# Local-attention tower: the queries' l2 norm as the scale of the exponential and a factor of its maximum

## The chip, the cores and the metric

The kernel runs on one core of one Trainium2 chip, in float32 throughout. Its time is the device time of one execution in microseconds; of the kernel before it is 5338.76 us, the median of three runs. The engines are TensorE (PE), VectorE (DVE), ScalarE (ACT), GpSimd (POOL) and SyncE (SP), which issues the transfers.

## What is computed

Two sequences of 1024 tokens pass an embedding, an attention block, a tower of six layers of local attention with feed-forward part, and a second layer with a gated scan and a mixture of experts. The change lies in the tower alone. Its attention, cut to what matters (16 heads of 64, windows of 64 rows that see themselves and the window before):

```python
def l2norm(t):
    return t / jnp.maximum(jnp.linalg.norm(t, axis=-1, keepdims=True), 1e-12)
...
q = l2norm(q) * qs
k = l2norm(k) * ksc
...
q = q * cos * scale + rotate_half(q) * sin * scale
k = k * cos * inv + rotate_half(k) * sin * inv
...
sim = jnp.einsum('bhwie,bhwje->bhwij', bq, bk2) * QK_SCALE
sim = jnp.where(mask, -jnp.finfo(sim.dtype).max, sim)
attn = jax.nn.softmax(sim, -1)
out = jnp.einsum('bhwij,bhwje->bhwie', attn, bv2)
```

Rotation and the gains are linear in q and k, so the factor one over the norm can be put on after them. A row of scores belongs to one query and one head, and so has one such factor.

## The kernel before

The tower is `local_tower`. Its unit of work is 128 rows of one of the two sequences in one layer: 6 layers x 8 tiles x 2 sequences, 96 units, k = 2u + b. Each engine runs its own hand-written row of steps, `slot(end, mid, front, ahead)`, once for each slot: the front steps (A) of unit k + 1, the middle steps (B) of unit k and the end steps (C) of unit k - 1 lie mixed in one slot. Inside an engine the order is as written; between engines only counting semaphores order the work (`PER_UNIT` says how many increments a unit makes on each, `nth` turns that into the value to wait for). A loop body holds two slots, for b = 0 and b = 1.

What a unit goes through:
- Front: TensorE projects to q, k and v in six matmul groups; ScalarE copies q and k to `raw` and their squares to `turn_s` (`keep_qk`, L1320 and L1321). VectorE sums the squares of 16 heads into `ss` (`sum_squares`, L1441, L1443) for each half (0 queries, 1 keys), multiplies by the cosine (L1451) and adds the sine part (L1459), which GpSimd makes (`turn`, L1603). Behind that, in the same function, GpSimd raises `ss` to the power -1/2 into `rn` (L1608): one number for each row, half and head.
- Middle: VectorE multiplies queries and keys by `rn` (`normalize`, L1467). TensorE transposes them (`turn_T`, L1146) and makes scores of 8 heads at a time (`scores`). VectorE adds the mask (L1425) and takes the maximum over 128 columns, negated, into `minus_max` (`largest`, L1433), for r = 0, 1 and e = 0, 1: four heads each. ScalarE takes the exponential, 16 instructions of 128x128, each followed by the reading of its accumulator, the row's sum (`exp`, L1350). VectorE takes the reciprocal of the sums and multiplies the probabilities by it (`scale_probs`, L1473, L1475), and only then TensorE transposes them (`probs_T`, L1183), ScalarE copies them (L1359), and TensorE weighs the values (`weigh`).
- End: output projection, residual (L1484), layer norm (L1494 to L1506; `keep_yT` is L1371), and the feed-forward part: VectorE adds biases (`keep_gate` L1514, `keep_up` L1522), ScalarE takes the Gelu (L1377), VectorE multiplies the two halves (`gated`, L1530), TensorE transposes (`ff_T`, L1260) and contracts; VectorE adds the result (L1536).

VectorE's row in a slot: both normalizations, residual and statistics, mask r = 0, norm, maxima r = 0, mask r = 1, maxima r = 1, squares of the next queries, gate 0, division r = 0, gate 1, cosine, up 0 and 1, division r = 1, squares of the next keys, gated 0 and 1, sine, cosine, sine, output.

GpSimd's row: window of keys moved (L1595), two small steps of the layer norm, then `turn` for queries and for keys. Its power for a half of the next unit waits until the unit before has no more use for `rn`: for the semaphore `turned`, which the normalization increments.

Of the kernel before, what the change touches and what calls it, by code (L numbers as in the profile page):

```python
# [21 lines left out]
ALU = mybir.AluOpType  # L22
ACT = mybir.ActivationFunctionType
AX = mybir.AxisListType.X
P = 128


def tower_consts(TILES):
    import numpy as np
    P, HD, WIN = 128, 64, 64  # L30
    T = TILES * P
    f32 = np.float32
    half = np.arange(0, HD, 2, dtype=f32)
    inv_freq = (f32(1.0) / np.power(f32(10000.0), half / f32(HD))).astype(f32)
    t = np.arange(T, dtype=f32)
    freqs = t[:, None] * inv_freq[None, :]
    freqs = np.concatenate([freqs, freqs], -1)
    base = (half + f32(0.4 * HD)) / f32(1.4 * HD)
    power = (t - T // 2) / f32(WIN // 2)
    scale = np.power(base[None, :], power[:, None]).astype(f32)  # L40
    scale = np.concatenate([scale, scale], -1)
    inv = (f32(1.0) / scale).astype(f32)
    sign = np.where(np.arange(HD) < HD // 2, -1.0, 1.0).astype(f32)
    cos, sin = np.cos(freqs), np.sin(freqs) * sign
    QK_SCALE = 8.0
    trig = np.stack([np.stack([cos * scale * QK_SCALE, sin * scale * QK_SCALE], 1), np.stack([cos * inv, sin * inv], 1)], 1)
    trig = trig.reshape(TILES, P, 4 * HD).astype(f32)
    i = np.arange(P)[:, None] % WIN
    c = np.arange(2 * WIN)[None, :]
    ok = (i <= c) & (c <= i + WIN)  # L50
    mask = np.repeat(np.where(ok, 0.0, -1e30)[None], TILES, 0)
    mask[0, :WIN, :WIN] = -1e30
    keep = np.ones((TILES, P, 1))
    keep[TILES - 1] = 0.0
    band = np.concatenate([mask, keep], -1).astype(f32)
    ident = np.eye(P, dtype=f32)
    shift = np.zeros((2, P, P), f32)
    shift[0, np.arange(P - 1), np.arange(1, P)] = 1.0
    shift[1, P - 1, 0] = 1.0
    return ident, trig, band, shift  # L60
# [733 lines left out]
def local_tower(nc, ident_dram, trig_dram, band_dram, shift_dram, h_dram, scale_dram, wqkv_dram, wo_dram,  # L794
# [6 lines left out]
    HD, WIN = 64, 64  # L801
    INNER = QKV // 3
    HEADS = INNER // HD
# [3 lines left out]
    TILES = (ROWS - 1) // P  # L807
# [5 lines left out]
    QUADS = PAIRS // 2  # L813
# [11 lines left out]
    with ExitStack() as ctx:  # L825
        ctx.enter_context(nc.cleanup_on_exit())
        def sb(name, shape):
            return ctx.enter_context(nc.sbuf_tensor("lt_" + name, shape, F32))
# [4 lines left out]
        def sem(name):  # L833
            return nc.alloc_semaphore("lt_" + name)
# [31 lines left out]
        turn_c = sb("turn_c", [P, 2, HEADS, HD])  # L866
        turn_s = sb("turn_s", [P, 2, HEADS, HD])
        ss = sb("ss", [P, 2, HEADS])
        rn = sb("rn", [P, 2, HEADS])
        sm = sb("sm", [P, 2, 2, QUADS, SEEN])  # L870
        minus_max = sb("minus_max", [P, 2, 2, QUADS])
# [27 lines left out]

        PER_UNIT = dict(  # L900
            xT_full=1, xT_kept=1, even_full=3, odd_full=3, even_kept=3, odd_kept=3,
            squares_summed=2, ss_ready=2, turn_s_ready=2, rn_ready=2, c_turned=2, added=2, turned=2, k_moved=1,
            turn_T_full=4, turn_T_kept=4, s0_full=2, s1_full=2, s0_drained=2, s1_drained=2, mx_ready=4, probs_ready=2,
            probs_T_full=4, probs_kept=4, rec_ready=2, scaled=2, weighed=2, oT_kept=2,
            projected=1, x1_added=1, shifted=1, stats_ready=2, mv_ready=1, ve_ready=1, rstd_ready=1, normed=1,
# [2 lines left out]
        s = {n: sem(n) for n in PER_UNIT}  # L908
# [5 lines left out]
        def nth(name, k, pos=0):  # L914

            return PER_UNIT[name] * (k + 2) + pos + 1
# [4 lines left out]
        def real(unit):  # L921
            u, b = unit
            return not isinstance(u, int) or 0 <= u < ITERS
# [16 lines left out]
        def only(unit):  # L940
            def run(f, *a):
                if real(unit):
                    f(*unit, *a)
            return run
# [161 lines left out]
        def _(pe):  # L1106
# [21 lines left out]

            def turn_T(u, b, g):
                k = 2 * u + b  # L1130
                if g % 2 == 0:
                    pe.wait_ge(s["turned"], nth("turned", k, g // 2))
                if g < 2:
                    pe.wait_ge(s["fT_kept"], nth("fT_kept", k - 2, g))
                    bank = p_bank[g]
                else:
                    if g == 2:
                        pe.wait_ge(s["out_added"], nth("out_added", k - 2))
                    if g == 3:
                        pe.wait_ge(s["xT_kept"], nth("xT_kept", k + 1) if real(((k + 1) // 2 if isinstance(u, int) else u, 0))  # L1140
                                   else nth("xT_kept", k))
                    pe.wait_ge(s[f"s{g - 2}_drained"], nth(f"s{g - 2}_drained", k - 1, 1))
                    bank = s_bank[g - 2]
                for i in range(4):
                    pair = 4 * (g % 2) + i
                    last = nc.tensor.transpose(bank[:, i * P:(i + 1) * P],  # L1146
                                               turn_c[:, g // 2, 2 * pair:2 * pair + 2, :].rearrange("p a d -> p (a d)"),
                                               ident[:, :])
                last.then_inc(s["turn_T_full"], 1)
# [158 lines left out]
        def _(act):  # L1308
# [37 lines left out]
            def exp(u, b, r, e):  # L1346
                act.wait_ge(s["mx_ready"], nth("mx_ready", 2 * u + b, 2 * r + e))
                for i in range(QUADS):
                    tile = sm[:, r, e, i, :]
                    last = nc.scalar.activation(tile, tile, ACT.Exp, bias=minus_max[:, r, e, i:i + 1],  # L1350
                                                accum_out=total[:, r, e, i:i + 1])
                if e == 1:
                    last.then_inc(s["probs_ready"], 1)
# [63 lines left out]
        def _(dve):  # L1417
# [11 lines left out]
            def largest(u, b, r):  # L1429
                k = 2 * u + b  # L1430
                for e in range(2):
                    dve.wait_ge(s[f"s{e}_drained"], nth(f"s{e}_drained", k, r))
                    nc.vector.reduce_max(minus_max[:, r, e, :], sm[:, r, e, :, :], AX, negate=True)\  # L1433
                        .then_inc(s["mx_ready"], 1)

            def sum_squares(u, b, half):
# [22 lines left out]
                nc.vector.tensor_tensor(turn_c[:, half, :, :], turn_c[:, half, :, :], turn_s[:, half, :, :], ALU.add)\  # L1459
                    .then_inc(s["added"], 1)  # L1460

            def normalize(u, b, half):
                k = 2 * u + b
                both = turn_c[:, half, :, :]
                dve.wait_ge(s["added"], nth("added", k, half))
                dve.wait_ge(s["rn_ready"], nth("rn_ready", k, half))
                nc.vector.tensor_tensor(both, both, rn[:, half, :].unsqueeze(2).to_broadcast([P, HEADS, HD]), ALU.mult)\  # L1467
                    .then_inc(s["turned"], 1)

            def scale_probs(u, b, r):  # L1470
# [67 lines left out]

            def slot(end, mid, front, ahead):
                C, B, A = only(end), only(mid), only(front)  # L1540
                B(normalize, 0)
                B(normalize, 1)
                C(add_residual)
                C(own_stats)
                C(shifted_stats)
                B(mask_scores, 0)
                C(norm)
                B(largest, 0)
                B(mask_scores, 1)
                B(largest, 1)  # L1550
                A(sum_squares, 0)
                C(keep_gate, 0)
                B(scale_probs, 0)
                C(keep_gate, 1)
                A(turn_cosine, 0)
                C(keep_up, 0)
                C(keep_up, 1)
                B(scale_probs, 1)
                A(sum_squares, 1)
                C(gated, 0)  # L1560
                C(gated, 1)
                A(add_sine, 0)
                A(turn_cosine, 1)
                A(add_sine, 1)
                C(output)
# [6 lines left out]
            nc.vector.memset(ff[:, :], 0.0)  # L1572
            nc.vector.memset(w2[:, FC - 1, :], 0.0).then_inc(consts_set, 1)
            slots(dve, slot)

        @block.gpsimd
        def _(pool):
# [19 lines left out]
            def turn(u, b, half):  # L1597
                k = 2 * u + b
                H2 = HD // 2
                pool.wait_ge(rot_ready, u + 2)  # L1600
                pool.wait_ge(s["ss_ready"], nth("ss_ready", k, half))
                for first, other in ((0, H2), (H2, 0)):
                    last = nc.gpsimd.tensor_tensor(  # L1603
                        turn_s[:, half, :, first:first + H2], raw[b][:, half, :, other:other + H2],
                        rot_s[:, half, first:first + H2].unsqueeze(1).to_broadcast([P, HEADS, H2]), ALU.mult)
                last.then_inc(s["turn_s_ready"], 1)
                pool.wait_ge(s["turned"], nth("turned", k - 1, half))
                nc.gpsimd.tensor_tensor(rn[:, half, :], ss[:, half, :], minus_half[:, :], ALU.pow)\  # L1608
                    .then_inc(s["rn_ready"], 1)

# [1042 lines left out]
```

## Time and profile before

| | us |
|---|---|
| runs of the kernel | 5336.25, 5338.76, 5342.21 |
| the profiled execution | 5336.15 |
| its span on the core | 5333.9 |
| PE busy (share of the span) | 4687.3 (88%) |
| DVE busy | 3533.2 (66%) |
| ACT busy | 2744.4 (51%) |
| POOL busy | 1864.0 (35%) |

The shares are averages over stages with different limits. The page divides the span in 40 equal slices of 133 us, which show where the tower is, and lists the groups of instructions with the idle time ahead of each. The order of the work inside a slot, and what ends each wait, is read from the timeline.

### The profile page before, as it was taken

The page shows a single profiled execution, that of the slowest core. Times are in us where ns is not written, and L with a number is a line of the kernel's source. Part 1 is how long each engine was busy: PE and PEld are TensorE (multiplying, and loading weights), DVE is VectorE, ACT ScalarE, POOL GpSimd, SP SyncE. Part 2 cuts the span into 40 slices and gives each one's busy share as a digit, 9 for nine tenths or more (in the row PEclk, how much of TensorE's full clock was granted, in tenths as well). Part 3 has the DMA queues.
Part 4 walks back from the last instruction along what each step waited for, and adds up shares of the span by engine and source line. Part 5 has one row for each costly group of instructions (what it writes and reads, how often), then busy time and mean ns, then how long its engine had stood idle before and what let it go on. Part 6 is the DMA issues. An engine that isn't in the chain of part 4 may idle for free. (4 is left out here: it accounts for less than half of the span.)

```text
span 5333.9 us, 99239 instructions
## 1 busy us (share of the span) xinstructions
PE 4687.3 (88%) x31792; PEld 3261.1 (61%) x31792; DVE 3533.2 (66%) x6096; ACT 2744.4 (51%) x7318; POOL 1864.0 (35%) x1348
## 2 busy tenths in 40 slices
PE   4699999599999999999999999999999958885999
PEld 2477777466666666666666666666666646664566
DVE  4566666477777777777777777777777756665222
ACT  1233333266666666666666666666666633332222
POOL 1000000154454555544544455555444523332000
PEclk8899999799999999999999999999999989897999
DMA  0000000311112111211121112111111120000000
GB/s 16 0 17 12 12 12 12 125 30 30 30 38 76 30 29 28 81 29 30 30 84 30 30 30 84 30 30 30 57 29 30 29 96 12 12 12 21 5 6 6
DMA packets 139150, 177.81 MB, mean 33 GB/s; under 512 B 27047, under 2 KB 116762, under 8 KB 137180
## 3 DMA queue, kind: packets, MB, share of 16 engines
q1 hardware_dynamic: 138332, 176.68, 11.3%
q0 software_dynamic: 768, 0.53, 0.0%
q8 instruction: 23, 0.38, 0.0%
q14 instruction: 27, 0.22, 0.0%
HBM read 99.01 MB, written 20.99 MB: 22 GB/s over the span
## 5 line engine op out<-in xcount | busy, mean ns | idle before, releaser
L1108 PE MATMUL lt_a<-lt_wqkv,lt_xsT 128*128 (+1 forms) x2304 | 1107.4, 604 | 1.3 <-ACT lt_xsT L1312 1.3
L1603 POOL TENSOR_TENSOR lt_turn_s<-lt_raw,lt_rot_s 128x512 f32<-128x512 f32 x384 | 570.7, 1508 | 794.5 <-DVE lt_ss L1443 794.5
L1608 POOL TENSOR_TENSOR lt_rn<-lt_ss,lt_minus_half 128x16 f32<-128x16 f32 x192 | 746.0, 3885 | 0.0
L1108 PEld LDWEIGHTS lt_a<-lt_wqkv,lt_xsT 128*128 128x128 f32 x2304 | 408.9, 191 | 329.4 <-issue 296.4
L1350 ACT ACTIVATE lt_sm<-lt_sm,lt_minus_max 128x128 f32<-128x128 f32 x1536 | 593.1, 391 | 0.6
L1320 ACT ACTIVATE lt_raw<-lt_a 128x512 f32<-128x512 f32 x384 | 227.5, 592 | 624.5 <-PE lt_a L1108 624.5
L1108 PE MATMUL lt_o<-lt_w,lt_yT 128*128 128x341 f32 x1536 | 474.7, 452 | 1.8 <-ACT lt_yT L1371 1.8
L621 ACT ACTIVATE ma_probs<-ma_s,ma_bias 128x128 f32<-128x128 f32 (+7 forms) x256 | 189.8, 741 | 412.2 <-DVE ma_bias L568 412.2
L1108 PEld LDWEIGHTS lt_o<-lt_w,lt_yT 128*128 128x128 f32 x1536 | 284.8, 191 | 161.3 <-issue 46.6
L508 PE MATMUL ma_s<-kT_all,ma_qz 128*128 (+3 forms) x768 | 324.8, 534 | 37.8 <-ACT ma_probs L621 28.7
L1108 PE MATMUL lt_o<-lt_wo,lt_oT 128*128 128x256 f32 x1536 | 347.2, 379 | 0.0
L1623 POOL TENSOR_TENSOR lt_rstd<-lt_ve,lt_minus_half 128x1 f32<-128x1 f32 x96 | 52.8, 550 | 839.4 <-DVE lt_ve L1499 839.4
L1459 DVE TENSOR_TENSOR lt_turn_c<-lt_turn_c,lt_turn_s 128x1024 f32<-128x1024 f32 x192 | 335.1, 1745 | 8.7 <-POOL lt_turn_s L1603 5.4
L1108 PEld LDWEIGHTS lt_o<-lt_wo,lt_oT 128*128 128x128 f32 x1536 | 291.8, 190 | 79.8 <-issue 45.0
L1183 PEld LDWEIGHTS lt_p<-lt_ident,lt_sm 128*128 128x128 f32 x1536 | 172.0, 141 | 250.6 <-issue 171.5
L1183 PE MATMUL lt_p<-lt_ident,lt_sm 128*128 128x128 f32 x1536 | 204.3, 276 | 121.4 <-DVE lt_sm L1475 121.4
L1350 ACT ACTIVATION_READ_ACCUMULATOR lt_sm<-lt_sm,lt_minus_max 128x1 f32 x1536 | 293.6, 191 | 0.0
L1475 DVE TENSOR_TENSOR lt_sm<-lt_sm,lt_rec 128x1024 f32<-128x1024 f32 x192 | 283.4, 1476 | 6.6
L535 PEld LDWEIGHTS ma_o<-v_all,ma_pT 128*128 128x128 f32 x2304 | 278.1, 192 | 5.7 <-issue 4.6
L535 PE MATMUL ma_o<-v_all,ma_pT 128*128 (+1 forms) x2304 | 277.3, 255 | 0.0
L1108 PE MATMUL lt_s<-lt_w,lt_fT 128*128 128x256 f32 x1152 | 274.3, 388 | 0.5 <-ACT lt_fT L1382 0.5
L774 POOL TENSOR_TENSOR mo_rstd<-mo_ve,mo_minus_half 128x1 f32<-128x1 f32 x16 | 8.4, 552 | 748.2 <-DVE mo_ve L760 748.2
(257 smaller groups left out, 9799.0 us busy)
## 6 DMA issues: line engine op xcount, KB each, us to landing
lt_v_back<-lt_v SPq DMA_DIRECT2D x192, 256.0 KB, 3.3
lt_wqkv<-in_ffn_wqkv SPq DMA_DIRECT2D x6, 3072.0 KB, 13.9
lt_xs<-tower_rows SPq DMA_DIRECT2D x192, 64.0 KB, 1.8
lt_x<-tower_rows SPq DMA_DIRECT2D x96, 128.0 KB, 2.0
tower_rows<-lt_out_tile SPq DMA_DIRECT2D x96, 128.0 KB, 1.7
ma_qz<-qT_all SPq DMA_DIRECT2D x64, 128.0 KB, 2.2
lt_w<-in_ffn_w SPq DMA_DIRECT2D x6, 1364.0 KB
lt_trig<-in_trig SPq DMA_DIRECT2D x48, 128.0 KB, 2.1
```

Source lines behind the costliest of these rows:

```text
L508: last = nc.tensor.matmul(s_bank[e][:, first:first + n], qz[e][:, qt * P:(qt + 1) * P], kT_all[:, bass.ds(within(it), 1), first:first + n] ...
L535: last = nc.tensor.matmul(o_bank[step % 2][:, e * VD:(e + 1) * VD], pT[g % 4][:, a, :], v_all[:, bass.ds(within(it), 1), kt, e * VD:(e + 1 ...
L621: nc.scalar.activation(probs[e][:, 0:(qt + 1) * P], s_bank[e][:, 0:(qt + 1) * P], ACT.Exp, bias=bias[e][:, :], scale=SCALE).then_inc(exp_d ...
L1108: return nc.tensor.matmul(out, lhsT, rhs, start=start, stop=stop)
L1183: last = nc.tensor.transpose(p_bank[g % 2][:, h * P:(h + 1) * P], sm[:, g // 2, e, i, :], ident[:, :])
L1320: nc.scalar.activation(raw[b][:, half, heads, :].rearrange("p h d -> p (h d)"), a_bank[j][:, :], ACT.Copy)
L1350: last = nc.scalar.activation(tile, tile, ACT.Exp, bias=minus_max[:, r, e, i:i + 1], accum_out=total[:, r, e, i:i + 1])
L1459: nc.vector.tensor_tensor(turn_c[:, half, :, :], turn_c[:, half, :, :], turn_s[:, half, :, :], ALU.add)\
L1475: nc.vector.tensor_tensor(sm[:, r, :, :, :], sm[:, r, :, :, :], rec[:, r, :, :].unsqueeze(3).to_broadcast([P, 2, QUADS, SEEN]), ALU.mult)\
L1603: last = nc.gpsimd.tensor_tensor(turn_s[:, half, :, first:first + H2], raw[b][:, half, :, other:other + H2], rot_s[:, half, first:first + ...
L1608: nc.gpsimd.tensor_tensor(rn[:, half, :], ss[:, half, :], minus_half[:, :], ALU.pow)\
L1623: nc.gpsimd.tensor_tensor(rstd[:, :], ve[:, :], minus_half[:, 0:1], ALU.pow).then_inc(s["rstd_ready"], 1)
```

## The change

The queries are no longer multiplied by `rn`. Scores and maxima are then those of unnormalized queries, with the keys normalized. The row's factor comes in later: the negated maximum is multiplied by it (four multiplications of 128x4 a unit, `rn` read with a stride of two heads), and the exponential takes it as its scale, a 128x1 operand from memory, beside its bias. The mask's constant is -1e22 for -1e30, as it is now multiplied too. The probabilities are divided by their sums ahead of the transposes, as before.

TensorE's transposes of the queries wait for `added` (the rotation) and those of the keys for `turned`, which has one increment a unit. A new semaphore `mx_found` stands between each maximum and its multiplication. GpSimd's power for the queries now waits until the sixteenth exponential of the unit before is done.

```diff
-            squares_summed=2, ss_ready=2, turn_s_ready=2, rn_ready=2, c_turned=2, added=2, turned=2, k_moved=1,
+            squares_summed=2, ss_ready=2, turn_s_ready=2, rn_ready=2, c_turned=2, added=2, turned=1, k_moved=1, mx_found=4,
...
             def turn_T(u, b, g):
                 k = 2 * u + b
-                if g % 2 == 0:
-                    pe.wait_ge(s["turned"], nth("turned", k, g // 2))
+                if g == 0:
+                    pe.wait_ge(s["added"], nth("added", k, 0))
+                elif g == 2:
+                    pe.wait_ge(s["turned"], nth("turned", k))
...
                 for i in range(QUADS):
-                    tile = sm[:, r, e, i, :]
+                    tile, head = sm[:, r, e, i, :], 2 * (QUADS * r + i) + e
                     last = nc.scalar.activation(tile, tile, ACT.Exp, bias=minus_max[:, r, e, i:i + 1],
+                                                scale=rn[:, 0, head:head + 1],
                                                 accum_out=total[:, r, e, i:i + 1])
...
                     nc.vector.reduce_max(minus_max[:, r, e, :], sm[:, r, e, :, :], AX, negate=True)\
+                        .then_inc(s["mx_found"], 1)
+                dve.wait_ge(s["rn_ready"], nth("rn_ready", k, 0))
+                for e in range(2):
+                    dve.wait_ge(s["mx_found"], nth("mx_found", k, 2 * r + e))
+                    nc.vector.tensor_tensor(minus_max[:, r, e, :], minus_max[:, r, e, :],
+                                            rn[:, 0, 2 * QUADS * r + e:2 * QUADS * (r + 1):2], ALU.mult)\
                         .then_inc(s["mx_ready"], 1)
...
-                B(normalize, 0)
-                B(normalize, 1)
+                B(normalize_k)
...
-                pool.wait_ge(s["turned"], nth("turned", k - 1, half))
+                if half == 0:
+                    pool.wait_ge(s["probs_ready"], nth("probs_ready", k - 1, 1))
+                else:
+                    pool.wait_ge(s["turned"], nth("turned", k - 1))
```

`normalize_k` is `normalize` for the keys alone.

## Rows read from the trace of the kernel before

**Rows 1.** Sums in a stretch: busy us (instructions) PE PEld DVE ACT POOL, PEclk, DMA.

```profile
2000.00:2500.00 500.00, 461.90 (x3562) 312.82 (x3560) 376.62 (x534) 326.38 (x908) 247.79 (x168) 1.00 0.15 43
```

**Rows 2.** List of waits: total us, times, longest.

```profile
PE lt_p L1260 <- DVE lt_ff L1530: 131.8, 95, 1.5
...
PE lt_p L1183 <- DVE lt_sm L1475: 121.4, 97, 3.8
```

**Rows 3.** Groups by line: busy us, mean ns | idle before. ScalarE's table load at the exponentials.

```profile
L1350 ACT ACT_TABLE_LOAD x49 | 62.9, 1283 | 0.9
```

**Rows 4.** Timeline, a loading slot: start, length in us, engine, line [idle before].

```profile
2404.07 2.35 DVE L1467 TENSOR_TENSOR lt_turn_c<-lt_turn_c,lt_rn 128x1024 f32<-128x1024 f32 x2
2408.82 0.42 DVE L1484 TENSOR_TENSOR lt_x<-lt_o,lt_x 128x256 f32<-128x256 f32 x1 [2.41 <-PE lt_o L1108]
...
2418.22 1.26 DVE L1433 TENSOR_REDUCE lt_minus_max<-lt_sm 128x4 f32<-128x512 f32 x2
2419.40 1.20 DVE L1441 TENSOR_REDUCE lt_ss<-lt_turn_s 128x16 f32<-128x1024 f32 x1
...
2422.49 0.20 DVE L1473 RECIPROCAL lt_rec<-lt_total 128x8 f32<-128x8 f32 x1 [1.23 <-ACT lt_sm L1350]
2422.72 1.74 DVE L1475 TENSOR_TENSOR lt_sm<-lt_sm,lt_rec 128x1024 f32<-128x1024 f32 x1
...
2424.59 1.09 PE L1183 MATMUL lt_p<-lt_ident,lt_sm 128*128 128x128 f32 x8 [1.81 <-DVE lt_sm L1475]
...
2428.67 1.23 DVE L1475 TENSOR_TENSOR lt_sm<-lt_sm,lt_rec 128x1024 f32<-128x1024 f32 x1
...
2431.14 2.00 DVE L1530 TENSOR_TENSOR lt_ff<-lt_ff,lt_gate 128x341 f32<-128x341 f32 x2
```

**Rows 5.** Timeline, the plain slot after it, from the squares to the reciprocal.

```profile
2454.10 1.21 DVE L1441 TENSOR_REDUCE lt_ss<-lt_turn_s 128x16 f32<-128x1024 f32 x1
2455.34 0.17 DVE L1443 TENSOR_SCALAR lt_ss<-lt_ss 128x16 f32<-128x16 f32 x1
...
2455.45 0.19 ACT L1350 ACTIVATION_READ_ACCUMULATOR lt_sm<-lt_sm,lt_minus_max 128x1 f32 x1
...
2455.57 0.51 DVE L1514 TENSOR_TENSOR lt_gate<-lt_o,lt_b 128x341 f32<-128x341 f32 x1
2456.00 0.19 DVE L1473 RECIPROCAL lt_rec<-lt_total 128x8 f32<-128x8 f32 x1
```

**Rows 6.** Groups by line and shape: ScalarE's 128x128 instructions, mean ns.

```profile
L1350 ACT ACTIVATE lt_sm<-lt_sm,lt_minus_max 128x128 f32<-128x128 f32 x1536 | 593.1, 391 | 0.6
...
L1371 ACT ACTIVATE lt_yT<-lt_p,lt_lnb,lt_lng 128x128 f32<-128x128 f32 x192 | 77.4, 453 | 52.2 <-PE lt_p L1231 48.7 <-DMA lt_w<-in_ffn_w 3.5
...
L1966 ACT ACTIVATE ga_gated<-ga_bank 128x128 f32<-128x128 f32 x64 | 16.8, 278 | 215.1 <-PE ga_bank L1798 215.1
```

**Rows 7.** Views of single lines: steps of VectorE's sequencer (DVEq), ns, where.

```profile
L1512 DVEq FUSED_REGOPS  x1: 90/90/90, 2455.3 to 2455.3; - x1
...
L1513 DVEq ALU_OP  x1: 40/40/40, 2455.5 to 2455.5; - x1
...
L1439 DVEq FUSED_REGOPS  x1: 81/81/81, 2453.0 to 2453.0; - x1
...
L1442 DVEq FUSED_REGOPS  x1: 53/53/53, 2453.4 to 2453.4; - x1
...
L1440 DVEq EVENT_SEMAPHORE  x1: 49/49/49, 2418.5 to 2418.5; - x1
```

**Rows 8.** Timeline of GpSimd and ScalarE in the loading slot.

```profile
2420.89 2.48 POOL L1603 TENSOR_TENSOR lt_turn_s<-lt_raw,lt_rot_s 128x512 f32<-128x512 f32 x2 [5.38 <-DVE lt_ss L1443]
2423.34 3.91 POOL L1608 TENSOR_TENSOR lt_rn<-lt_ss,lt_minus_half 128x16 f32<-128x16 f32 x1
...
2426.39 1.06 ACT L1359 ACTIVATE lt_pT<-lt_p 128x512 f32<-128x512 f32 x2
...
2431.31 2.96 POOL L1603 TENSOR_TENSOR lt_turn_s<-lt_raw,lt_rot_s 128x512 f32<-128x512 f32 x2 [4.06 <-DVE lt_ss L1443]
```

More of the change, by code:

```diff
@@ L50, in tower_consts @@
     ok = (i <= c) & (c <= i + WIN)
-    mask = np.repeat(np.where(ok, 0.0, -1e30)[None], TILES, 0)
-    mask[0, :WIN, :WIN] = -1e30
+    mask = np.repeat(np.where(ok, 0.0, -1e22)[None], TILES, 0)
+    mask[0, :WIN, :WIN] = -1e22
     keep = np.ones((TILES, P, 1))
@@ L1460, in add_sine, with normalize_k @@
                     .then_inc(s["added"], 1)
-            def normalize(u, b, half):
+            def normalize_k(u, b):
                 k = 2 * u + b
[L1464 to L1467, printed above, removed]
+                keys = turn_c[:, 1, :, :]
+                dve.wait_ge(s["added"], nth("added", k, 1))
+                dve.wait_ge(s["rn_ready"], nth("rn_ready", k, 1))
+                nc.vector.tensor_tensor(keys, keys, rn[:, 1, :].unsqueeze(2).to_broadcast([P, HEADS, HD]), ALU.mult)\
                     .then_inc(s["turned"], 1)
```

## The prediction, made before the changed kernel was run

> **What bounds the kernel now.** I read the sums by stretches first, for how full the engines are inside the tower and at what clock: in 500 us out of its middle TensorE is busy for 462 at its whole clock, 2.4 GHz, VectorE for 377, ScalarE for 326, GpSimd for 248 [rows 1]. Then the list of waits, for what TensorE still waits for there: once in nearly every slot (97 times, 1.25 us) it stands ahead of the transposes of the probabilities until VectorE has divided them, and once (95 times, 1.39 us) ahead of the transposes of the feed-forward part until VectorE has made the second gated half [rows 2]. Everything else in a slot TensorE does back to back. So a slot is TensorE's work plus these two waits, and both end on VectorE. Last the timelines of two neighbouring slots. They are of two kinds, 48 of each: in one ("loading") ScalarE loads its table in front of the exponentials (49 loads on that line), in the other ("plain") it has done so at the slot's start [rows 3].
>
> In the loading slot VectorE idles 1.23 us until the first eight exponentials are there, and TensorE idles 1.81 us in all [rows 4]. In the plain slot VectorE takes the reciprocal straight behind its own earlier work: nothing idles ahead of it [rows 5]. Both matter below: there the lengthening of VectorE's own row of work counts whole, here it may be covered.
>
> **Part 1, one normalization fewer: nothing.** The pair of normalizations takes 2.35 us [rows 4], about 1.2 each. But behind them VectorE idles 2.41 us until TensorE has made the output projection, which stands in TensorE's own order ahead of the transposes of the queries. The removed 1.2 only lengthens that idle. What is late next is TensorE, which gains nothing: its transposes of the queries wait for no VectorE work in the steady state. Were that cover gone, the saving would be 1.2 us in 96 slots. The first slot of the tower may gain about 1 us; I leave it out.
>
> **Part 2, a pointer as scale of the exponential.** Nothing before shows an exponential with scale and bias both from memory. The nearest rows are 128x128 activations: with neither 278 ns, with both 453 ns, so 88 ns for each; the exponential with the bias alone takes 391 [rows 6]. I take 0.088; the bounds are 0 (hidden in the pipeline) and 0.175 (both pointers' price for the one). Eight exponentials go ahead of the first division: ScalarE gives its sums 0.70 later; all sixteen: 1.41 later. The Trainium skill ("ScalarE: Activation LUTs", section "What ACT_TABLE_LOAD costs") says that each such operand adds about 93 ns; that would make the same two delays 0.74 and 1.49, a rule that speaks against this change and agrees with the rows.
>
> **Part 3, four small multiplications on VectorE.** Each pair follows the two maxima of its half. Their own length is that of the 128x16 instruction beside them, 0.17 us [rows 5]. What counts is when the next large instruction starts. Now two reductions (0.67 each, overlapping by 0.08) let the next instruction start 0.59 after the second's start [rows 4]. Afterwards the second multiplication needs the second maximum: an instruction that needs the one before it starts 0.03 to 0.04 after its end [rows 5], so 0.71 after the reduction's start. Its wait holds VectorE's sequencer, and what stands behind it there, waits and register steps that now run ahead under a reduction, comes after it. The price of such a step is seen behind the 128x16 instruction, which also had to wait: the next starts 0.23 later [rows 5], with two steps of 0.09 and 0.04 between [rows 7], so each costs its length and 0.05.
> - First half: one short wait, about 0.10. The next starts at 0.81, was 0.59: +0.22 in both kinds.
> - Second half, plain slot: four steps, from 0.081 to 0.053, 0.22 together [rows 7], with 4 x 0.05 a 0.42. The reduction of the squares starts at 1.13 for 0.59: +0.54. In the loading slot it is three steps of about 0.05 [rows 7], 0.31 in all: +0.44.
> - Sum: +0.77 plain, +0.67 loading. Lower bound: no step queues, 0.2 for each pair, 0.4. Upper bound: each multiplication costs what the reciprocal costs before the division that needs it, 0.23 [rows 4], with the steps on top: 1.2.
>
> **Where it lands, plain slot.** VectorE's row is what the division waits for: reciprocal at 2456.00 becomes 2456.77. ScalarE is earlier: the eighth sum was read by 2455.64 [rows 5] and comes 0.70 later, 2456.34. GpSimd's rotation, which starts when VectorE has the squares, moves by the same 0.77 and so keeps its place to the division. TensorE, waiting, is 0.77 later.
>
> **Loading slot.** The 0.67 would be covered by the 1.23 of idle, and ScalarE asks for 0.70: division issued at 2422.72 + 0.70 = 2423.42. But the division and GpSimd's two rotations don't run together. It took 1.74, and takes 1.23 undisturbed; it ended at 2424.46, so it really began at 2423.23, 0.14 before the rotations' end at 2423.37 [rows 4, 8]. The rotations start after the squares, so they move by 0.67 to 2424.04, the division begins at 2423.90 and ends at 2425.13: +0.67. With ScalarE alone it would be 2424.65, +0.19; I take the former, as the row shows just this wait. The Trainium skill ("SBUF — State Buffer", section "SBUF: two separate sides") calls the ports that the two engines share an exclusive lock, held for the whole instruction; by that rule +0.67, by a proportional slowing nearer +0.4; the row agrees with the lock.
>
> **What is moved.** GpSimd's power for the queries waited for the normalization, long past; it now waits for all sixteen exponentials. They end 1.41 later, when ScalarE turned to the copies at 2426.39: 2427.80, and with 3.91 for the power [rows 8] GpSimd is free at 2431.71. Queued behind it are the keys' rotation and the keys' power. The keys' rotation started at 2431.31 and with the slot's shift is due at 2431.98: 0.27 us to spare. On ScalarE the copies of the first transposed probabilities come up to 1.4 late; TensorE then stands up to 1 us at the weighing, but that comes out of its 1.39 ahead of the feed-forward transposes. Free: the mask's constant, the new semaphore, the earlier wait of TensorE.
>
> **Sum.** 48 x 0.77 + 48 x 0.67 = 69 us, on the profiled execution's 5336.15 (span 5333.9 and 2.3 around it): 5405. The median of the runs is 2.6 above that execution: 5408.
>
> **Rivals.**
> 1. The steps do not queue (chance 0.20). Then VectorE has +0.4, the plain slot goes by ScalarE or VectorE, +0.41, the loading slot by the rotations, +0.40: 96 x 0.4 = 39, 5378. For it: steps that run ahead cost nothing now. Against: behind the 128x16 instruction they do. The Trainium skill ("VectorE: DVE Perf Modes", section "The DRAIN you can't avoid") has it that a semaphore behind each instruction costs nothing extra, which is this case.
> 2. More than my sum (0.15): 1.2 on each slot by the upper bound of part 3, or the scale pointer at its upper bound: 96 x 1.2 = 115, 5454. It decides if the three added waits bring register steps of their own that don't fit under the reductions.
> 3. The late power frees the gated halves (0.12). Two gated halves take 2.00 us, because the keys' rotation begins 0.17 after the first and blocks the second [rows 4, 8]; undisturbed they would be 0.94 (such a 128x341 instruction takes 0.51 [rows 5]). If GpSimd came to that rotation after the second half's issue, 1.06 would be saved. That issue is at 2431.14 + 0.67 + 0.43 = 2432.24, GpSimd is free at 2431.71: it decides at 0.53 more. In the loading slots alone it makes them +0.67 - 1.06 = -0.39 at best, or about 0 with ScalarE's late copies, beside 48 x 0.77 for the others: 5357 to 5376 (0.07). In both kinds of slot it beats the added work: 96 x (1.06 - 0.72) = 33 us gained, 5306, faster than before (0.05).
> 4. It does nothing visible (0.05): pointer free, multiplications under waits that I took for none: 5339.
> 5. TensorE's waits become long enough for its clock to fall from 2.4 to 1.2 GHz in places (0.03). The loading slot's wait goes from 1.8 to 2.5 us; no wait of 1.8 us has lowered it [rows 1, 4]. Above 5454.
>
> **How the numbers follow.** My case has 0.45, 5392 to 5425 with its rounding of steps. Time: 5408. Range: my case, rival 1, the upper half of the first part of 3 and the lower part of 2, from 5366 to 5438; outside lie the faster case, the invisible one, the upper part of 2, and 5: some 0.2. A difference under 0.2%, 10.7 us, can't be told from none. Faster by more: 0.06. Within: 0.06. Slower by more: 0.88.
>
> **What would show it.** The exponential's mean: 479 ns, accumulator read as before. VectorE: four 128x4 multiplications of some 0.17 a slot, and from the second reduction's start to the squares' reduction 1.13 (plain) and 1.02 (loading). TensorE's wait ahead of the probabilities' transposes: 1.25 to 1.97 on average; its other wait still there, some shorter, with a new one at the weighing. VectorE's idle ahead of the residual: 2.4 to about 3.6. The keys' rotation still under the second gated half. I am wrong if steps run ahead of a held wait, if the division gets the ports between the two rotations, or if the power comes half a microsecond later than summed.

## The result, and the profile after

| | before | changed |
|---|---|---|
| median of the runs on the same chip | 5340.49 us (4 runs, 5336.25 to 5342.62) | 5463.23 us (4 runs, 5457.73 to 5466.38) |
| ratio | | 1.023, 95% interval 1.0212 to 1.0247 |
| the profiled execution's own span | 5333.9 us | 5456.0 us |
| mean granted TensorE clock over the span | 0.963 | 0.954 |

The changed kernel is slower, as forecast, but by 123 us where 69 were summed, and its time lies above the range. The profiled execution lost 122.1 us.

Sums by stretches of the changed kernel, columns as in [rows 1]; the last two lines are the TensorE transposes and matmuls behind the wait for the probabilities, in two loading slots:

```profile
2000.00:2500.00 500.00, 454.61 (x3453) 308.00 (x3452) 350.71 (x554) 331.63 (x860) 227.56 (x164) 0.99 0.15 43
...
2262.90:2266.30 3.40, 3.38 (x16) 2.26 (x16) 1.96 (x3) 3.40 (x12) 0.47 (x1) 1.00 0.00 0
...
2332.90:2336.20 3.30, 3.30 (x10) 2.35 (x9) 0.85 (x2) 3.28 (x12) 1.01 (x1) 0.50 0.00 0
```

In the middle of the tower TensorE no longer has its whole clock throughout (0.99 on average, [rows 1] had 1.00). The two short stretches show what that average is made of: behind the same wait one slot runs at 1.00 (2.4 GHz), the other at 0.50 (1.2 GHz), with TensorE busy through both.

List of waits of the changed kernel, total us, times, longest, as [rows 2]:

```profile
DVE lt_x L1493 <- PE lt_o L1108: 329.1, 96, 3.6
...
PE lt_p L1185 <- DVE lt_sm L1484: 183.0, 97, 4.5
...
PE lt_p L1262 <- DVE lt_ff L1539: 62.8, 61, 1.5
...
PE lt_o L1108 <- ACT lt_pT L1362: 25.9, 42, 3.1
...
PE lt_o L1108 <- DVE lt_ff L1531: 19.6, 23, 1.0
```

TensorE's wait ahead of the probabilities went from 121.4 to 183.0 us, 1.25 to 1.89 a slot. The one ahead of the feed-forward transposes fell from 131.8 to 62.8, and a new one stands at the weighing. The list puts it down to ScalarE's copies in some slots and to VectorE's bias additions in others; an experiment below shows that in loading slots it is the copies. VectorE's idle ahead of the residual grew from 201.4 to 329.1 us, 2.1 to 3.4 a slot: that is where the removed normalization went.

Groups by line and shape, busy us and mean ns, as [rows 6]; the last line is of the kernel before:

```profile
L1352 ACT ACTIVATE lt_sm<-lt_sm,lt_minus_max,lt_rn 128x128 f32<-128x128 f32 x1536 | 735.1, 483 | 0.6
...
L1441 DVE TENSOR_TENSOR lt_minus_max<-lt_minus_max,lt_rn 128x4 f32<-128x4 f32 x384 | 53.5, 157 | 0.0
...
L1108 PE MATMUL lt_o<-lt_w,lt_yT 128*128 128x341 f32 x1536 | 520.8, 486 | 1.9 <-ACT lt_yT L1374 1.9
...
L1108 PE MATMUL lt_o<-lt_w,lt_yT 128*128 128x341 f32 x1536 | 474.7, 452 | 1.8 <-ACT lt_yT L1371 1.8
```

The exponential's pointer costs 92 ns (391 to 483). The last two lines are the surprise: the first feed-forward matmuls, which the change doesn't touch, take 486 ns on average, where they took 452. Half of them follow the wait for the probabilities.

Timeline of a loading slot of the changed kernel, as [rows 4] (start, length, engine, line, idle before), with lines of several engines and others left out between them; the last two lines are from a loading slot two further on:

```profile
2256.20 1.27 DVE L1436 TENSOR_REDUCE lt_minus_max<-lt_sm 128x4 f32<-128x512 f32 x2
2257.38 0.28 DVE L1441 TENSOR_TENSOR lt_minus_max<-lt_minus_max,lt_rn 128x4 f32<-128x4 f32 x2
2257.73 1.22 DVE L1450 TENSOR_REDUCE lt_ss<-lt_turn_s 128x16 f32<-128x1024 f32 x1
2259.24 2.48 POOL L1611 TENSOR_TENSOR lt_turn_s<-lt_raw,lt_rot_s 128x512 f32<-128x512 f32 x2 [5.95 <-DVE lt_ss L1452]
2261.01 0.20 DVE L1482 RECIPROCAL lt_rec<-lt_total 128x8 f32<-128x8 f32 x1 [1.43 <-ACT lt_sm L1352]
2261.24 1.55 DVE L1484 TENSOR_TENSOR lt_sm<-lt_sm,lt_rec 128x1024 f32<-128x1024 f32 x1
2262.92 1.09 PE L1185 MATMUL lt_p<-lt_ident,lt_sm 128*128 128x128 f32 x8 [2.36 <-DVE lt_sm L1484]
2263.85 2.46 PE L1108 MATMUL lt_o<-lt_w,lt_yT 128*128 128x341 f32 x8
2265.65 1.06 ACT L1362 ACTIVATE lt_pT<-lt_p 128x512 f32<-128x512 f32 x2
2267.23 0.34 PE L1108 MATMUL lt_o<-lt_pT,lt_v_back 128*64 128x64 f32 x4 [0.92 <-DVE lt_ff L1531]
2269.47 2.02 DVE L1539 TENSOR_TENSOR lt_ff<-lt_ff,lt_gate 128x341 f32<-128x341 f32 x2
2269.64 2.99 POOL L1611 TENSOR_TENSOR lt_turn_s<-lt_raw,lt_rot_s 128x512 f32<-128x512 f32 x2 [0.88 <-DVE lt_ss L1452]
...
2332.29 1.49 PE L1185 MATMUL lt_p<-lt_ident,lt_sm 128*128 128x128 f32 x8 [2.36 <-DVE lt_sm L1484]
2333.57 3.79 PE L1108 MATMUL lt_o<-lt_w,lt_yT 128*128 128x341 f32 x8
```

Both slots waited 2.36 us, 1.81 in [rows 4]. In the first the eight matmuls behind it took 2.46 us, in the second 3.79. GpSimd still starts the keys' rotation 0.17 after the first gated half and the pair still takes 2.02: the late power changed nothing there. VectorE's second reduction starts 0.67 before 2256.20 + 1.27, at 2256.80; the squares' reduction follows 0.93 later, where 0.59 stood before.

The slots themselves, by the timeline of the whole tower, from one slot's output addition on VectorE to the next one's, in medians:

| | loading | plain |
|---|---|---|
| before | 34.62 | 33.42 |
| changed, clock at 1.00 throughout | 35.19 (+0.57; forecast +0.67) | 34.18 (+0.76; forecast +0.77) |
| changed, clock at 0.50 for a while | 36.86, in 29 of the 47 measured | one slot |

So 48 x 0.57 + 48 x 0.76 = 64 us come from slots that are longer at whole clock, and 30 x 1.67 = 50 us from the clock. Of the 8 left, 4 lie ahead of the tower's first output addition (1114.05 us from the start, 1110.29 before) and the rest behind the tower. These two stretches differ by up to 10 us among the kernels below, which hardly differ there, so the 8 are left unexplained.

The division in the plain slot is worth a look. Rotations and division there, in the kernel before and in the changed one without the multiplications (the second experiment below):

```profile
2455.59 3.49 POOL L1603 TENSOR_TENSOR lt_turn_s<-lt_raw,lt_rot_s 128x512 f32<-128x512 f32 x2 [5.39 <-DVE lt_ss L1443]
...
2456.23 1.71 DVE L1475 TENSOR_TENSOR lt_sm<-lt_sm,lt_rec 128x1024 f32<-128x1024 f32 x1
```

```profile
2278.35 3.49 POOL L1605 TENSOR_TENSOR lt_turn_s<-lt_raw,lt_rot_s 128x512 f32<-128x512 f32 x2 [5.39 <-DVE lt_ss L1446]
...
2279.41 1.29 DVE L1478 TENSOR_TENSOR lt_sm<-lt_sm,lt_rec 128x1024 f32<-128x1024 f32 x1
```

The division is issued 0.64 us behind the rotations' start in the first and 1.06 in the second, and ends 2.35 behind it in both. So in the plain slot too it is GpSimd's rotation that sets its end, here the first of the pair, and with it the place of the squares on VectorE, not VectorE's own arrival at the reciprocal.

### The profile page after: what moved, and what is told of

Same layout as the page of the kernel before. It is cut to its first block and busy times, and to the rows that moved or that the text cites. A ratio compares the mean times of both kernels' runs of the same rounds, so it can differ in the third digit from the quotient of the medians.

```text
span 5456.0 us, 99624 instructions
## 1 busy us (share of the span) xinstructions
PE 4745.7 (87%) x31792; PEld 3293.7 (60%) x31792; DVE 3450.5 (63%) x6384; ACT 2885.4 (53%) x7318; POOL 1773.7 (33%) x1348
## 5 line engine op out<-in xcount | busy, mean ns | idle before, releaser
L1619 POOL TENSOR_TENSOR lt_rn<-lt_ss,lt_minus_half 128x16 f32<-128x16 f32 x192 | 652.3, 3397 | 268.3 <-ACT lt_sm L1352 268.3
L1352 ACT ACTIVATE lt_sm<-lt_sm,lt_minus_max,lt_rn 128x128 f32<-128x128 f32 x1536 | 735.1, 483 | 0.6
L1108 PE MATMUL lt_o<-lt_w,lt_yT 128*128 128x341 f32 x1536 | 520.8, 486 | 1.9 <-ACT lt_yT L1374 1.9
L1108 PEld LDWEIGHTS lt_o<-lt_w,lt_yT 128*128 128x128 f32 x1536 | 310.6, 208 | 181.3 <-issue 81.4
L1185 PE MATMUL lt_p<-lt_ident,lt_sm 128*128 128x128 f32 x1536 | 211.1, 282 | 183.0 <-DVE lt_sm L1484 183.0
L1352 ACT ACTIVATION_READ_ACCUMULATOR lt_sm<-lt_sm,lt_minus_max,lt_rn 128x1 f32 x1536 | 293.3, 191 | 0.0
L1460 DVE TENSOR_TENSOR lt_turn_c<-lt_raw,lt_rot_c 128x1024 f32<-128x1024 f32 x192 | 265.9, 1385 | 0.0
```

The costliest lines, as they stand in the source:

```text
L1108: return nc.tensor.matmul(out, lhsT, rhs, start=start, stop=stop)
L1185: last = nc.tensor.transpose(p_bank[g % 2][:, h * P:(h + 1) * P], sm[:, g // 2, e, i, :], ident[:, :])
L1460: nc.vector.tensor_tensor(turn_c[:, half, :, :], raw[b][:, half, :, :], rot_c[:, half, :].unsqueeze(1).to_broadcast([P, HEADS, HD]), ALU.m ...
```

## The experiments

In the tables below "loading" and "plain" are these medians of slots at whole clock, "falls" the slots with a stretch at 0.50.

**Is it the clock?** The changed kernel, with 16 transposes of the identity into a bank that is free, ahead of the wait for the probabilities in loading slots; nothing reads them.

```diff
 def probs_T(u, b, g):
-    pe.wait_ge(s["scaled"], nth("scaled", k, g // 2))
     if g == 0:
         ...
+        if b == 0:
+            for _ in range(16):
+                nc.tensor.transpose(p_bank[0][:, 0:P], ident[:, :], ident[:, :])
+    pe.wait_ge(s["scaled"], nth("scaled", k, g // 2))
```

> The changed kernel, and in the loading slots TensorE, instead of idling ahead of the transposes of the probabilities, makes 16 transposes of the identity into the same bank (about 1.7 us of the 2.36 us of wait), overwritten after. Theory C (clock): in two thirds of the loading slots the clock falls to 1.2 GHz for 3.41 us behind the wait, at 1.67 us each, some 50 us in all; filled, it stays, and the time is 5340 + 64 to 70 = 5404 to 5412, with the clock inside the tower at 1.00. Theory S (the exponential's pointer operand on ScalarE, 16 x 0.092 x 96 = 141 us less some cover, makes the whole loss): nothing changes, 5463.

Measured: 5414.85 us, 1.0136 (1.0119 to 1.0153). Slots 35.14 and 34.25, falls in 0 of 47 loading slots and 2 others. A stretch through the tower, of the changed kernel and then of this one:

```profile
1200.00:4300.00 3100.00, 2812.19 (x21296) 1906.63 (x21295) 2185.14 (x3433) 2064.47 (x5368) 1416.80 (x1012) 0.98 0.14 39
```

```profile
1200.00:4300.00 3100.00, 2883.55 (x22279) 1987.05 (x22278) 2216.57 (x3482) 2096.11 (x5459) 1436.27 (x1027) 1.00 0.14 40
```

TensorE does more work and the kernel is 48.4 us faster, with its slots as long as the changed kernel's at whole clock. The clock's share is shown, and what is left, 74 us, is near the 69 of the sum.

**Which half of the change costs?** Three kernels: without the scale of the exponential, without the multiplications, without both. They leave the queries' norm out of the exponential, of the maximum, and of both.

```diff
# e2: changed kernel
-                                                scale=rn[:, 0, head:head + 1],
# e3: changed kernel; e4 is both
...
-                        .then_inc(s["mx_found"], 1)
-                dve.wait_ge(s["rn_ready"], nth("rn_ready", k, 0))
-                for e in range(2):
-                    dve.wait_ge(s["mx_found"], nth("mx_found", k, 2 * r + e))
-                    nc.vector.tensor_tensor(minus_max[:, r, e, :], ...)
                         .then_inc(s["mx_ready"], 1)
```

> The changed kernel with the exponential's scale left at the constant 1 (the queries' norm is then left out of the exponential), the four multiplications kept. Theory C: the plain slot goes by VectorE's row, the loading slot's division by GpSimd's rotation, neither by ScalarE, so each slot keeps its length and TensorE its wait of 2.36 us: 5455 to 5466, the clock falling as often. Theory S: the loss goes, 5340 to 5350.

> The changed kernel without the four multiplications of the maxima (the maxima are then not scaled), the pointer as scale kept. Theory C: VectorE's row is as before; the division waits for ScalarE, plain slot +0.38, loading slot +0.22 (the rotation ends 0.5 earlier than in the changed kernel): 48 x 0.60 = 29, 5369, and TensorE's wait in the loading slot is 2.03 us, between 1.81 (clock never fell) and 2.36 (fell in two thirds): if it falls as often, 50 more, 5419. Theory S: nearly all the loss stays, 5455 to 5463.

> The changed kernel with neither: constant scale, no multiplications (the queries' norm is left out altogether); what stays is one normalization fewer and the moved waits, GpSimd's late power among them. Theory C: the removed normalization only lengthens VectorE's idle ahead of the residual, the late power has 0.3 us to spare: 5337 to 5343. Rival: the late power costs something by itself, over 5350, or frees the gated halves, under 5330.

| | us | ratio | loading | plain | falls |
|---|---|---|---|---|---|
| changed | 5463.23 | 1.023 | 35.19 | 34.18 | 29 + 1 |
| no scale | 5453.87 | 1.0214 (1.0197 to 1.0231) | 35.17 | 34.18 | 26 + 1 |
| no multiplications | 5408.29 | 1.0124 (1.0107 to 1.0141) | 35.13 | 33.69 | 13 + 1 |
| neither | 5341.69 | 1.0004 (0.9995 to 1.0014) | 34.61 | 33.42 | 0 |

Lists of waits of the three, in that order:

```profile
PE lt_p L1185 <- DVE lt_sm L1483: 178.9, 97, 2.4
```

```profile
PE lt_p L1185 <- DVE lt_sm L1478: 137.7, 97, 4.5
```

```profile
DVE lt_x L1486 <- PE lt_o L1108: 326.4, 96, 3.6
...
PE lt_p L1185 <- DVE lt_sm L1477: 119.8, 97, 3.8
```

With neither, the kernel still has one normalization fewer and the late power for the queries, and it is as fast as before: VectorE's idle ahead of the residual is 326.4 us and nobody gains by it. Part 1 and the harmless late power are shown. The multiplications alone make nearly the whole loss. The pointer alone costs a loading slot 0.51 too, where the prediction had 0.19 by ScalarE alone, and a plain one 0.27. VectorE's row is unchanged there. In the loading slot TensorE's wait ahead of the probabilities is only 0.22 longer (2.03), in the plain slot the division ends when it did. The slots lose the rest later: the weighing starts 25.76 us into a loading slot (24.25 before), 0.5 behind the end of the copies that ScalarE makes late. Each half of the change alone brings the loading slot to about the same 35.15; together they don't add.

**Do the steps behind the multiplications queue?** The second pair alone is moved behind the reduction of the squares; `scale_largest` is what `largest` did behind its two maxima.

```diff
                 B(largest, 0)
+                B(scale_largest, 0)
                 B(mask_scores, 1)
                 B(largest, 1)
                 A(sum_squares, 0)
+                B(scale_largest, 1)
                 C(keep_gate, 0)
                 B(scale_probs, 0)
```

> The changed kernel; the second half's pair of multiplications moved on VectorE behind the squares of the next queries, so that no register steps stand behind its held wait ahead of them. Theory Q (the steps behind a held wait made 0.77 and 0.54 out of four multiplications of 0.17): VectorE's row ahead of the squares is +0.22 for both kinds; GpSimd's rotation starts 0.22 later; divisions end 0.22 to 0.4 later; TensorE's wait in the loading slots about 2.03, where the clock fell in 13 slots: 5341 + 96 x 0.25 + 20 = 5380 to 5395. Against Q (the multiplications' own length is what counts, wherever they stand): as the changed kernel, 5463.

Measured: 5409.62 us, 1.0127 (1.0109 to 1.0145); slots 35.12 and 33.73, falls in 13 loading slots and one other. The forecast, 5395 at most, was missed. Ahead of the squares VectorE's row is now longer by 0.20 and 0.28, not 0.54 and 0.73, and the squares' reduction follows the second maximum by 0.59 as it did before. So the plain slot gets back 0.45, since squares and rotations come 0.45 earlier. But the pair is not free in its new place: it puts off the reciprocal of the plain slot by 0.23 and the first gate of the loading slot by 0.22, for 0.44 and 0.34 in the old place. So some 0.2 of its price in the plain slot and 0.1 in the loading slot came from standing there, behind a wait that is held, with the sequencer's steps behind it; the rest is the two instructions. The loading slot gained only 0.07, so it is held by something else by then.

**What holds the loading slot then?** At the weighing TensorE's sequencer waits first for the copies and then has further waits to take. Here the copies' wait is put last: once in the changed kernel, once on top of the edit above.

```diff
 def weigh(u, b, r):
-    pe.wait_ge(s["probs_kept"], nth("probs_kept", k, 2 * r + 1))
     if r == 0:
         ...
     pe.wait_ge(s["oT_kept"], nth("oT_kept", k - 1, r))
+    pe.wait_ge(s["probs_kept"], nth("probs_kept", k, 2 * r + 1))
```

> The changed kernel; on TensorE, the weighing's wait for the copied probabilities is put behind its other waits instead of ahead of them, so that the steps of the sequencer between them run while it waits. The copies end 25.20 us into a loading slot and the weighing begins at 25.75. If those steps (about 0.5 us) lie in the gap, it begins at 25.3. The loading slot is then held by the rotations alone and stays at about 35.15 (from 35.19), since that limit is nearly as late; fewer TensorE idle, perhaps fewer falls of the clock: 5440 to 5463. If ScalarE itself (not the steps) makes the gap: no change of the 25.75.

> The same in the kernel of e6 (second pair of multiplications behind the squares), where the loading slot stood at 35.11 although its transposes began only 0.23 later than before the change. If the late weighing holds it there: weighing at 25.3 instead of 25.76, loading slot 34.65 to 34.90, plain slot unchanged 33.73, and 10 to 30 us less than e6: 5380 to 5400. If something else holds it: 35.1 and 5409.

Measured: alone 5460.76 us, 1.0215 (1.0198 to 1.0232), slots 35.18 and 34.18, falls in 27 loading slots and one other. So it brings nothing in a slot that is held by its division. On top of the other edit 5393.47 us, 1.009 (1.0074 to 1.0107), slots 34.86 and 33.73, falls in 9. The weighing starts 0.4 earlier, at 25.35 for 25.76. Lists of waits without and with it:

```profile
PE lt_p L1185 <- DVE lt_sm L1487: 146.6, 97, 4.5
...
PE lt_o L1108 <- ACT lt_pT L1362: 50.7, 40, 2.4
PE lt_o L1108 <- DVE lt_ff L1534: 41.4, 42, 1.0
```

```profile
PE lt_p L1185 <- DVE lt_sm L1487: 148.2, 97, 2.8
...
PE lt_o L1108 <- ACT lt_pT L1362: 37.8, 43, 1.6
...
PE lt_o L1108 <- DVE lt_ff L1534: 25.5, 43, 0.7
```

So the loading slot has two limits near each other, +0.57 by the division and +0.50 by the copies, and the second carries 0.4 of TensorE's own steps.

**Does a longer wait make the clock fall?** The kernel before, with two reductions of a constant between reciprocal and division in loading slots, whose results nobody reads.

```diff
                 nc.vector.reciprocal(rec[:, r, :, :], total[:, r, :, :]).then_inc(s["rec_ready"], 1)
+                if r == 0 and b == 0:
+                    nc.vector.reduce_max(idle0[:, :], scales[:, 0:4, :, :].rearrange("p l a d -> p l (a d)"), AX)
+                    nc.vector.reduce_max(idle1[:, :], scales[:, 0:4, :, :].rearrange("p l a d -> p l (a d)"), AX)
```

> The kernel before, with two idle reductions of 128x512 (0.67 us each, of the gains, into tiles that nobody reads) on VectorE between the reciprocal and the division of the first half, in the loading slots alone. Nothing of the change is in it. They put TensorE's wait from 1.81 to about 2.35 us, the length it has in the changed kernel (2.36). Theory C: 48 x 0.53 = 25 us by length, and the clock falls in about two thirds of the loading slots at 1.67 us: 5341 + 25 + 48 = 5414. If the fall needs something else of the change: 5366.

Measured: 5378.65 us, 1.0065 (1.0047 to 1.0084); loading 35.12, plain 33.42, falls in 8 of 47, where two thirds were forecast. Its waits:

```profile
PE lt_p L1184 <- DVE lt_sm L1479: 143.4, 97, 2.8
```

TensorE waits 2.31 us where it waited 1.81, and the clock falls in a kernel that has nothing else of the change. That the wait's length can do it is shown. How often it does is not explained by the length alone. Over all kernels here, in loading slots of 47: 29, 26 and 27 at 2.36 us; 8 at 2.31; 13, 13, 15 and 9 at 2.03; none at 1.81 and at 1.30.

The trace of the kernel before already had such cases at the tower's ends. Timeline of TensorE there, and sums by stretches, where the clock is the third number from the end:

```profile
1066.09 1.09 PE L1183 MATMUL lt_p<-lt_ident,lt_sm 128*128 128x128 f32 x8 [1.70 <-DVE lt_sm L1475]
1069.03 0.34 PE L1108 MATMUL lt_o<-lt_pT,lt_v_back 128*64 128x64 f32 x4 [1.84 <-ACT lt_pT L1359]
...
4293.66 1.09 PE L1183 MATMUL lt_p<-lt_ident,lt_sm 128*128 128x128 f32 x8 [3.78 <-DVE lt_sm L1475]
...
4312.39 0.69 PE L1231 MATMUL lt_p<-lt_ident,lt_yn 128*128 128x128 f32 x2 [2.38 <-DVE lt_yn L1506]
```

```profile
1069.50:1072.90 3.40, 3.40 (x27) 2.14 (x24) 3.37 (x5) 0.60 (x1) 3.40 (x1) 0.50 0.02 5
...
4291.00:4300.00 9.00, 5.45 (x56) 4.13 (x56) 5.06 (x9) 8.01 (x29) 0.00 (x0) 1.00 0.00 0
4312.20:4319.00 6.80, 6.00 (x12) 3.52 (x13) 1.01 (x3) 1.29 (x3) 0.65 (x1) 0.50 0.00 0
```

Two waits of 1.70 and 1.84 us close together were followed by 1.2 GHz, one of 2.38 too, and one of 3.78 by none. In the kernel with neither half of the change the same wait of 3.78 was followed by 1.2 GHz, so it goes both ways. What decides beside the length of a single wait stays open.

**Is the place of the squares the lever?** The kernel before and the changed one, each with the reduction of the squares put behind the division.

```diff
                 B(largest, 1)
-                A(sum_squares, 0)
                 C(keep_gate, 0)
                 B(scale_probs, 0)
+                A(sum_squares, 0)
```

> The kernel before, with the squares of the next queries moved on VectorE from ahead of the division of the first half to behind it. By the reading that VectorE's row and GpSimd's rotations set the division: the division needs neither wait for them, TensorE's transposes start 0.5 to 0.6 earlier in both kinds of slot; GpSimd's power then ends so late that the keys' rotation comes behind the second gated half, which frees up to 1 us more of TensorE's other wait: 5240 to 5300. If the late squares come back as a wait for the cosine or the ups: 5330 to 5360.

> The same move in the changed kernel. The division then waits for ScalarE's exponentials alone, 0.7 later than before; rotation out of the way; TensorE's wait in the loading slots about 2.0: 5300 to 5380, always above the kernel before with the same move by some 40 to 60, since ScalarE's eight longer exponentials now count whole.

| | us | ratio | loading | plain | falls |
|---|---|---|---|---|---|
| before, moved | 5262.67 | 0.9854 (0.9836 to 0.9872) | 33.82 | 32.52 | 0 |
| changed, moved | 5406.83 | 1.0118 (1.01 to 1.0136) | 35.13 | 33.69 | 15 |

Timeline of a loading slot of the former, and its list of waits:

```profile
2420.61 1.26 DVE L1433 TENSOR_REDUCE lt_minus_max<-lt_sm 128x4 f32<-128x512 f32 x2
...
2423.37 0.20 DVE L1473 RECIPROCAL lt_rec<-lt_total 128x8 f32<-128x8 f32 x1 [0.59 <-ACT lt_sm L1350]
2423.61 1.22 DVE L1475 TENSOR_TENSOR lt_sm<-lt_sm,lt_rec 128x1024 f32<-128x1024 f32 x1
2424.75 1.21 DVE L1441 TENSOR_REDUCE lt_ss<-lt_turn_s 128x16 f32<-128x1024 f32 x1
```

```profile
PE lt_o L1108 <- DVE lt_ff L1522: 76.3, 94, 1.1
...
PE lt_p L1183 <- DVE lt_sm L1475: 68.9, 53, 3.8
```

The division takes 1.22 where it took 1.74 [rows 4], since GpSimd's rotations, which wait for the squares, come after it; and the reduction of 1.2 us no longer stands ahead of the reciprocal. TensorE's wait falls from 121.4 to 68.9 us. The power for the queries ends at 28.70 us into the slot (27.25 in the changed kernel), so late that the keys' rotation comes behind the second gated half, which takes 0.51 for 1.58: rival 3's mechanism does exist, in another order of the work. This version beats both kernels, by 1.5% the one before. In the changed kernel the same move ends at 35.13 and 33.69, the slots of the changed kernel without multiplications, and above the forecast of 5380. There the copies are late by the exponentials' 1.47, the weighing starts at 25.76 again, and it holds the slot, whatever VectorE does. With the squares moved, the change as a whole costs 144 us, 1.31 a loading slot and 1.17 a plain one, some 20 us of it by the clock. That this is the pointer's price, and not the multiplications', is argued from the equal slots; the kernel with the squares moved and the pointer alone was not run.

**Both levers on the kernel before.** The squares moved and the copies' wait put last.

> The same in the kernel of e7 (the kernel before with the squares behind the division), where the copies end at 23.43 and the weighing begins at 24.25 in a loading slot, and both gaps lie on TensorE's row: weighing up to 0.4 earlier, slots up to 0.4 shorter: 5225 to 5263.

Measured: 5271.07 us, 0.9864 (0.9847 to 0.988), slots 33.82 and 32.62. No gain, where up to 0.4 a slot was forecast. In the kernel with the squares moved the copies end at 23.43, but the weighing starts at 24.25, behind VectorE's first addition of the ups, which ends at 24.12 as the squares now stand ahead of it. With the copies' wait last it starts at 24.36: now their wait is the step taken behind the held one.

## Why the prediction missed

- **Where it failed: rival 5, the clock.** The text gave it 0.03 and the sum no term, on "no wait of 1.8 us has lowered it". That held for the regular slots and proved too little: their waits end at 1.81, and the sum itself made one of 2.5. It did not hold at the tower's ends, where the trace had the clock fall at waits of 1.84 and 2.38, and stay up at one of 3.78 (the longest of [rows 2]). In the changed kernel waits of 2.36 were followed by 1.2 GHz in 29 of 47 loading slots, 1.67 us each, 50 us in all. It should have been a term with both ends, 0 and 48 times the cost of eight matmuls and what follows at half the clock.
- **Part 1: right.** The removed normalization went into VectorE's idle ahead of the residual, and the kernel with that alone is 1.0004 of the one before.
- **Part 2: right in size, wrong in reach.** 92 ns for 88. But its delay at the copies was said to come "out of its 1.39"; alone it costs 0.51 and 0.27 a slot. In the changed kernel it is hidden beside VectorE's longer row, so the sum was saved by a second limit and not by the reason given. Missed was TensorE's own lag of 0.4 behind the copies. That the sum without the clock came near is in this part luck.
- **Part 3: right in kind, slightly large.** VectorE's row: +0.54 in loading slots for +0.67, +0.73 in plain ones for +0.77. First pair 0.20 and 0.28 for 0.22, second 0.34 and 0.44 for 0.44 and 0.54. The working behind it is only half borne out: the queued steps of the second pair were summed to 0.31 and 0.42, and moving the pair took some 0.1 and 0.2 out of the row up to the first gate and the reciprocal. Rival 1, steps that don't queue at all, had 0.4 for the row and falls with its 0.54 and 0.73.
- **Landing, plain slot: the size right, the holder not.** +0.76 for +0.77. But "VectorE's row is what the division waits for" is wrong: without the multiplications the reciprocal comes 0.41 late, by ScalarE, and the division still ends when it did before. It waits for GpSimd's first rotation, and that for the squares. Since squares and reciprocal move by nearly the same here, the number came out all the same.
- **Landing, loading slot: near, by the mechanism named.** +0.57 for +0.67, held by the rotations: without the scale, when ScalarE asks for nothing, the slot is still 35.17 and the division takes 2.29 under the rotations. The Trainium skill ("SBUF — State Buffer", section "SBUF: two separate sides") calls the ports that the two engines share an exclusive lock, held for the whole instruction; this agrees, as does the division's 1.22 once the rotations come after it, and the plain slot, where the division gets in between the two rotations.
- **The late power: right.** The power for the queries came late and the keys' rotation still under the second gated half. It had more to spare than summed, 0.89 for 0.27, because the power took 2.93 us there, not 3.91.

## What to carry to other kernels

Trading a long instruction for short ones pays only if the long one stood on the path; here it stood ahead of an idle of 2.4 us, and what replaced it stood ahead of the one division that all wait for. Count such short instructions with the wait that they bring and what queues behind it, and put one that must wait behind a long independent instruction: here that made the pair cheaper by 0.1 to 0.2 us, and took it off the path to the rotations. Ask of each long instruction which other engine starts on its result; the squares set the division through GpSimd's rotations. And when a sum lengthens a wait of TensorE beyond those of the regular slots at whole clock, look at every stretch of the trace at 1.2 GHz and at what stood before it: the clock is an open term of that sum, here nearly as large as the rest of it.

## What was not expected of the hardware

- The granted clock fell from 2.4 to 1.2 GHz at waits of 2.03 to 2.36 us in a tower in which TensorE is busy for 455 of 500 us, in 8 to 29 of 47 slots, and at none of 1.81 in the regular slots. At the tower's ends it fell once at 1.84, just behind another wait, and at 3.78 in one kernel and not in another. This is unexplained.
- A wait that is held makes what stands behind it late: some 0.1 to 0.2 us for the moved pair on VectorE, 0.4 at the weighing on TensorE, where only the order of the waits was changed.
- GpSimd's power of 128x16 took 2.93 us in its new place and 3.91 in its old [rows 8]. It isn't the place. In the kernel before with the longer wait, the power still starts right behind the rotations, and the division comes later:

```profile
2443.02 2.93 POOL L1612 TENSOR_TENSOR lt_rn<-lt_ss,lt_minus_half 128x16 f32<-128x16 f32 x1
...
2443.43 1.22 DVE L1479 TENSOR_TENSOR lt_sm<-lt_sm,lt_rec 128x1024 f32<-128x1024 f32 x1
```

In [rows 4, 8] the division is under way when the power starts at 2423.34, and lasts until 2424.46; the power takes 0.98 longer. So the power waits for the end of a division that runs already, and is not slowed by one that starts after it.
